# Attention scores and projection as three rounded products on halves, with ScalarE and VectorE reordered and a rounded gated bias

**Profiler page.** One profiled execution on the slowest core, in us unless ns is written; L12 is line 12 of the kernel. 1 busy time (PEld: TensorE's weight loads), 2 busy tenths in 40 slices (PEclk: granted clock), 3 DMA queues, 4 the chain that ended last, 5 costly groups with the idle time before them and its releaser, 6 DMA issues. The chain is left out here.

```text
span 860.5 us, 19957 instructions
## 1 busy us (share of the span) xinstructions
PE 781.8 (91%) x5634; PEld 575.7 (67%) x5634; DVE 581.1 (68%) x1454; ACT 469.1 (55%) x1096; POOL 220.2 (26%) x342
## 2 busy tenths in 40 slices
PE   6989555899999993999999999999969999999996
PEld 3769555678888871444454444444439999999996
DVE  1886888288888881455555555555555888888886
ACT  4871544356666651555555555555545565555553
POOL 3451744012222234211111111111121232232322
PEclk9999655799999995999999999999998999999999
DMA  9920234212111114222222221222200111111111
GB/s 179 200 28 2 69 88 101 69 28 48 47 46 47 46 48 103 67 61 58 74 61 56 76 60 55 74 64 55 64 15 20 28 29 37 27 27 37 27 28 36
DMA packets 109183, 49.14 MB, mean 57 GB/s; under 512 B 92855, under 2 KB 108299, under 8 KB 109148
## 3 DMA queue, kind: packets, MB, share of 16 engines
q1 hardware_dynamic: 108548, 48.61, 24.4%
q10 hardware_dynamic: 312, 0.08, 0.1%
q0 software_dynamic: 288, 0.02, 0.0%
HBM read 29.01 MB, written 13.37 MB: 49 GB/s over the span
## 5 line engine op out<-in xcount | busy, mean ns | idle before, releaser
L1372 ACT ACTIVATE attn<-at_scores 96x768 f32<-96x768 f32 x128 | 96.3, 802 | 37.9 <-PE at_scores L1296 37.9
L104 POOL TENSOR_TENSOR ln_variance<-ln_power,norm_consts 96x4 f32<-96x4 f32 x64 | 16.1, 252 | 370.6 <-DVE ln_power L98 370.6
L1410 DVE COPY xm<-at_xm 128x384 f32<-128x384 f32 x64 | 35.7, 558 | 105.7 <-PE at_xm L1282 105.7
L1296 PE MATMUL at_scores<-xm,x_scored 64*96 64x384 f32 x512 | 99.4, 507 | 3.4 <-issue 2.7
L1303 PE MATMUL at_ax<-attn,x_tokens 96*64 96x384 f32 x512 | 95.3, 493 | 0.0
L1414 DVE COPY attn_x<-at_ax 128x384 f32<-128x384 f32 x128 | 70.8, 555 | 34.6 <-PE at_ax L1303 31.2
L1130 DVE TENSOR_TENSOR gated<-hidden,ex_gate 128x384 f32<-128x384 f32 x128 | 68.8, 550 | 27.0 <-ACT hidden L1093 15.1
L1611 PE MATMUL la_y<-down_low,hidden_high 128*128 128x256 f32 (+1 forms) x384 | 83.1, 298 | 0.0
L1611 PE MATMUL la_y<-down_high,hidden_high 128*128 128x256 f32 (+1 forms) x384 | 78.3, 286 | 0.4 <-DVE chosen_output L1752 0.4
L1611 PE MATMUL la_y<-down_high,hidden_low 128*128 128x256 f32 (+1 forms) x384 | 78.0, 285 | 0.0
L1093 ACT ACTIVATE hidden<-ex_up,up_bias 128x384 f32<-128x384 f32 x128 | 69.1, 578 | 6.2 <-PE ex_up L1007 4.3
(11 more groups left out here) (187 smaller groups left out, 1729.9 us busy)
## 6 DMA issues: line engine op xcount, KB each, us to landing
x_projected<-xt_dram SPq DMA_DIRECT2D x64, 96.0 KB, 2.4
x_scored<-xt_dram SPq DMA_DIRECT2D x64, 96.0 KB, 2.4
image<-in_x SPq DMA_DIRECT2D x8, 441.0 KB
xs<-ln_high SPq DMA_DIRECT2D x32, 96.0 KB, 2.3
xs<-ln_low SPq DMA_DIRECT2D x32, 96.0 KB, 2.3
xn_dram<-ln_out SPq DMA_DIRECT2D x32, 96.0 KB, 1.7
xt_dram<-ln_turned SPq DMA_DIRECT2D x64, 48.0 KB, 2.0
x_tokens<-xn_dram SPq DMA_DIRECT2D x32, 96.0 KB, 2.0
```

The lines of the kernel that those rows point to most:

```text
L1296: last = nc.tensor.matmul(ps_s[b % 2][0:T, bank(s)], x[q][side(s), b * T:(b + 1) * T], mv, start=True, stop=True)
L1372: nc.scalar.activation(attn[b][:, :].rearrange("p (s n) -> p s n", s=2), ps_s[b % 2][0:T, :].rearrange("p (s n) -> p s n", s=2)[:, :, 0:CH ...
L1410: nc.vector.tensor_copy(m[q][:, k * GT:(k + 1) * GT], ps_m[:, bank(0)]).then_inc(even_copied, 1)
```

**Old kernel.**

| | before |
|---|---|
| median time of 3 runs | 864.51 us (864.3 to 864.61) |
| profiled execution: time, span | 862.32 us, 860.5 us |
| TensorE (PE) busy | 781.8 us, 91% |
| VectorE (DVE) busy | 581.1 us, 68% |
| ScalarE (ACT) busy | 469.1 us, 55% |
| GpSimd (POOL) busy | 220.2 us, 26% |
| granted TensorE clock, mean | 0.941 of full speed |
| PE, DVE, ACT busy in 480 to 600 us (attention) | 118.65, 69.02, 69.15 of 120 us |
| PE, DVE, ACT busy in 225 to 355 us (experts, then the start of attention) | 113.04, 86.31, 70.96 of 130 us |

**Reference program.**

```python
h = h + _L0_ffn_ref(_layernorm(h), router_w, w1, b1, w2, b2)   # out += combine[:, e] * (gelu(x @ w1[e] + b1[e]) @ w2[e] + b2[e])
h = h + _L1_attn_ref(_layernorm(h), Wq, Wk, Wv, Wo)
# attention, 8 heads, F = 64
q, k, v = (x @ W for W in (Wq, Wk, Wv))
attn = sigmoid(einsum('bifh,bjfh->bijh', q, k) * sqrt(F))
out = relu(einsum('bijh,bjfh->bifh', attn, v).reshape(b * s, f * h) @ Wo)
```

**Change tried.** In attention, each tile of inputs is loaded once and split by GpSimd into a rounded high part and a rest. Projection and scores become three rounded products each (high by high, high by low, low by high). Of a projected bank ScalarE makes the rounded high part and VectorE the rest, where each copied every second bank before. On ScalarE, `norm_square` and the fourth sigmoid move back; on VectorE, `norm_centre` moves behind two copies and `split_low` ahead. The loops turn four groups at a time. The first two tiles are loaded and split in the experts stage, the loads of the last layer's weights move into its loop, and their splits on GpSimd into the first groups of attention. The gated bias of the experts becomes rounded, with the gates at 16 more partition rows, and moves into `residual`.

```diff
# attention, TensorE
 def project(g, r, p, edge):
-    pe.wait_ge(even_copied, n); pe.wait_ge(odd_copied, n)
-    for s in range(2):
-        matmul(ps_m[:, bank(s)], P["score"][side(s), ...], xp[q][side(s), :], start=True, stop=True)
+    pe.wait_ge(xm_low, n * 2)
+    for i, (w, x) in enumerate(((score_high, xh[r]), (score_low, xh[r]), (score_high, xl[r]))):
+        for s in range(2):
+            matmul(ps_m[:, bank(s)], w[side(s), ...], x[side(s), :], start=(i == 0), stop=(i == 2))
 def scores(g, r, b, edge):
-    for s in range(2):
-        matmul(ps_s[b % 2][0:T, bank(s)], x[q][side(s), ...], mv, start=True, stop=True)
+    for i, (x, m) in enumerate(((xh[r], mh[q]), (xh[r], ml[q]), (xl[r], mh[q]))):
+        for s in range(2):
+            matmul(ps_s[b % 2][0:T, bank(s)], x[side(s), ...], mv, start=(i == 0), stop=(i == 2))
# attention, ScalarE: order of the body
-weigh 0, weigh 1, copy_odd 0, norm_square, split_high, weigh 2, weigh 3, copy_odd 1, copy of attn_sum, copy of xs
+weigh 0, weigh 1, round_projected 0 (2 banks), split_high, weigh 2, norm_square, round_projected 1 (2 banks),
+copy of attn_sum, weigh 3, copy of xs
# attention, VectorE: order of the body
-norm_scale, norm_sum, copy_even 0, norm_centre, keep 2, keep 3, copy_even 1, norm_power, split_low, keep 0, keep 1, h
+norm_scale, norm_sum, rest_projected 0 (2 banks), keep 2, keep 3, norm_centre, split_low,
+rest_projected 1 (2 banks), norm_power, keep 0, keep 1, h
# attention, GpSimd, for the group two ahead
+def split_x(nc, pool, P, g, r):
+    tensor_tensor(xh[r], x, one.to_broadcast([128, GT]), ALU.mult)
+    tensor_tensor(xl[r], x, xh[r], ALU.subtract)
# experts
 def residual(g, r, edge):
     matmul(ps_down[:, 0:GH], stack_ident, of_half(x, 1), start=True, ...)
+    matmul(ps_down[:, 0:GH], down_bias, of_half(gate[r], 1), ...)              # rounded
     matmul(ps_down[0:D, 0:GH], stack_ident[:, D:2 * D], of_half(x, 0), ...)
+    matmul(ps_down[0:D, 0:GH], down_bias[:, D:2 * D], of_half(gate[r], 0), ...)  # rounded
 def down(g, r, edge):
-    for s in range(2):
-        matmul(ps_down[side(s), 0:GH], down_bias, of_half(gate[r].bitcast(F32), s), ...)
+# SyncE at the edges NG - 2 and NG - 1: load_x of tiles 0 and 1; GpSimd: split_x; late_loads at edge 5
```

More of the change, by code:

```diff
@@ L26 @@
 RING = 4
-WEIGHT_LOADS = 19
+WEIGHT_LOADS = 21
+GATE_COPY = 32
 HID = 256
@@ L192, in tokens @@
         ident_loaded = sem("ident_loaded")
-        images = [sem(f"image_loaded{k}") for k in range(NC)]
+        images = [sem(f"image_loaded{k}") for k in range(4)]
         text = [sem(f"text_loaded{k}") for k in range(NC)]
@@ L237, in tokens @@
                      A["L0_ffn_w2"].rearrange("(k two) f c -> (two f) k c", two=2)),
-                    (P["up_bias"][:, :], A["L0_ffn_b1"].rearrange("(k two) f -> (two f) k", two=2)),
-                    (P["down_bias"][0:NE, :], A["L0_ffn_b2"]), (P["down_bias"][NE:2 * NE, :], A["L0_ffn_b2"])]
+                    (P["up_bias"][:, :], A["L0_ffn_b1"].rearrange("(k two) f -> (two f) k", two=2))]
+        weights += [(P["bias_raw"][at + i * NE:at + (i + 1) * NE, D:2 * D], A["L0_ffn_b2"]) for at in (0, GATE_COPY) for i in range(2)]
         assert len(weights) == WEIGHT_LOADS
@@ L248, in load @@
                     sp.dma_start(x[k % 4][:, :].rearrange("p (b c) -> p b c", b=CB),
-                                 A["x"][k * CB:(k + 1) * CB, 0].rearrange("b r c -> r b c")).then_inc(images[k], 16)
+                                 A["x"][k * CB:(k + 1) * CB, 0].rearrange("b r c -> r b c")).then_inc(images[k % 4], 16)
                     if k == 0:
@@ L294, in filter_rows @@
                 def filter_rows(k):
-                    pe.wait_ge(images[k], 16)
+                    pe.wait_ge(images[k % 4], 16 * (k // 4 + 1))
                     if k >= 2:
@@ L961, in load @@
                         sp.wait_ge(downed, g - (RING - 1))
[L962 to L965, removed]
+                    for at in (0, GATE_COPY):
+                        for i in range(2):
+                            sp.dma_start(gate[r][at + i * NE:at + (i + 1) * NE, :].bitcast(F32),
+                                         P["gates"][i, bass.ds(g, 1)].rearrange("o e b t -> (o e) (b t)")
+                                         ).then_inc(gate_loaded[r], 16)
                 def body(g, r, edge):
@@ L987, in body @@
                                          ).then_inc(xt_stored[q], 16)
+                    if edge in AHEAD:
+                        t = edge - AHEAD[0]
+                        sp.wait_ge(xt_stored[t], 32)
+                        load_x(sp, P, t, t)
                     if edge == 5:
@@ L990, in body @@
                             sp.wait_ge(P["gates_stored"][k], 64)
+                        with nc.allow_non_contiguous_dma(reason="a few small transposed weights"):
+                            for dst, raw in late_loads(A, P):
+                                sp.dma_start(dst, raw).then_inc(P["late_loaded"], 16)
                 run_rings(sp, body, *RUN)
-                with nc.allow_non_contiguous_dma(reason="a few small transposed weights"):
-                    for dst, raw in late_loads(A, P):
-                        sp.dma_start(dst, raw).then_inc(P["late_loaded"], 16)
                 for i in range(2):
@@ L1173, in _ @@
                     nc.gpsimd.memset(t[:, :].bitcast(F32), 0.0).then_inc(gate_cleared, 1)
+                nc.gpsimd.memset(P["one"][:, :], 1.0).then_inc(score_split, 1)
+                nc.gpsimd.tensor_copy(P["score_high"][:, :], P["score"][:, :]).then_inc(score_split, 1)
+                pool.wait_ge(score_split, 2)
+                nc.gpsimd.tensor_tensor(P["score_low"][:, :], P["score"][:, :], P["score_high"][:, :].bitcast(F32),
+                                        ALU.subtract)
                 def body(g, r, edge):
@@ L1193, in late_loads, with load_x @@
     return loads
+def load_x(sp, P, g, q):
+    for s in range(2):
+        sp.dma_start(P["x_raw"][q][s * D:(s + 1) * D, :], P["xt_dram"][:, bass.ds(g * GT, GT)]
+                     ).then_inc(P["x_loaded"][q], 16)
+def split_x(nc, pool, P, g, r):
+    (xh, xl), x = P["x_parts"], P["x_raw"][r % 2]
+    pool.wait_ge(P["x_loaded"][r % 2], nth_of_parity(g, r % 2) * 32)
+    nc.gpsimd.tensor_tensor(xh[r][:, :], x, P["one"][:, :].to_broadcast([128, GT]), ALU.mult).then_inc(P["x_high"], 1)
+    pool.wait_ge(P["x_high"], g + 1)
+    nc.gpsimd.tensor_tensor(xl[r][:, :], x, xh[r][:, :].bitcast(F32), ALU.subtract).then_inc(P["x_low"], 1)
 def attention(nc, sb, pb, sem, A, P):
@@ L1206, in attention @@
         xn = [scratch(f"ln4_out{i}", [T, GB * D]) for i in range(2)]
-        xp = [scratch(f"x_projected{i}", [128, GT]) for i in range(2)]
-        x = [scratch(f"x_scored{i}", [128, GT]) for i in range(2)]
+        x = P["x_raw"]
+        xh, xl = P["x_parts"]
         xt = [scratch(f"x_tokens{i}", [T, GB * D]) for i in range(2)]
-        m = [scratch(f"xm{i}", [128, CH * GT]) for i in range(2)]
+        mh, ml = ([scratch(f"xm_{n}{i}", [128, CH * GT], F32R) for i in range(2)] for n in ("high", "low"))
         attn = [scratch(f"attn{i}", [T, HEADS * T]) for i in range(GB)]
@@ L1216, in attention @@
         ps_x = [pb(f"at_ax{i}", [128, 512]) for i in range(2)]
-        xp_loaded = [sem(f"at_xp_loaded{i}") for i in range(2)]
-        x_loaded = [sem(f"at_x_loaded{i}") for i in range(2)]
+        x_loaded = P["x_loaded"]
+        tokens_loaded = [sem(f"at_tokens_loaded{i}") for i in range(2)]
+        x_low = P["x_low"]
         projected = sem("at_xm_projected")
-        even_copied = sem("at_xm_even_copied")
-        odd_copied = sem("at_xm_odd_copied")
+        xm_high = sem("at_xm_high")
+        xm_low = sem("at_xm_low")
         scored = sem("at_scored")
@@ L1245, in _, with body @@
             def _(sp):
[L1246 to L1249, removed]
-                        for s in range(2):
-                            sp.dma_start(xp[1 - q][side(s), :], P["xt_dram"][:, bass.ds((g + 1) * GT, GT)]
-                                         ).then_inc(xp_loaded[1 - q], 16)
+                def body(g, r, edge):
+                    q = r % 2
+                    if at_least(edge, -2, 2) and within(edge, -2):
+                        sp.wait_ge(x_low, g + 1)
+                        load_x(sp, P, g + 2, q)
                     if within(edge, 0):
                         if at_least(edge, 0, 2):
-                            sp.wait_ge(scored, (g - 1) * GB)
                             sp.wait_ge(applied, (g - 1) * GB)
-                        for s in range(2):
-                            sp.dma_start(x[q][side(s), :], P["xt_dram"][:, bass.ds(g * GT, GT)]
-                                         ).then_inc(x_loaded[q], 16)
                         sp.dma_start(xt[q][:, :], P["xn_dram"][:, bass.ds(g * GB * D, GB * D)]
-                                     ).then_inc(x_loaded[q], 16)
+                                     ).then_inc(tokens_loaded[q], 16)
```

(122 more changed lines are left out.)

87 lines of the change are left out of this document (53 added, 34 removed).

**After the run.** Change in run time: -3.6%.

The changed kernel takes 832.95 us (median of 4 runs, 831.55 to 836.03) against 864.4 us before in the same runs: a ratio of 0.9642, with a 95% interval of 0.9614 to 0.967. The forecast of 853 us had the direction, and its range of 836 to 864 missed the time. The profiled execution took 832.38 us, with a span of 830.2 us.

A forecast was written before the change was run, and what follows sets the result against it. The prediction took TensorE to set attention's pace before, and the ScalarE and VectorE chain to bound it after the change. From 864.5 us it took 6 in attention and 5 at the boundary: 853.5, forecast as 853 us, between 836 and 864.

The forecast's parts named there:

- What TensorE saves: Attention: three rounded products take 0.52 us a pair, not 0.68; six pairs save about 1 us a group, 30 in all.
- the length of the chain through ScalarE and VectorE: Attention: passes of 0.4 to 0.6 us make a loop of 8.7 to 9.1 us, so only about 6 us gained.
- the loop closes on TensorE alone: Attention: if nothing but TensorE holds the loop, 8.2 us a group and a kernel near 832 us.
- the chain was a danger: Attention: ScalarE and VectorE chain closes at 9.6 us, costing 15 us over 32 groups: 874 us; chance of slower 0.14.
- The gated bias: Experts: rounded it costs perhaps 0.2 us less, but stands ahead of the last two up products; counted as nothing.
- The boundary: Experts to attention: early loads and splits remove about half of TensorE's 10.8 us wait for the first tile, 5 us.

**Why the prediction was wrong.**

The direction was right; the size, 853 us forecast and 832.95 measured, was not. The main cause of the gain is that three rounded products on halves cost TensorE less than one f32 product, and that the new orders of ScalarE and VectorE let attention run at TensorE's shorter pace: from the first to the last score product it takes 263.3 us instead of 287.0. Both halves are shown: with one f32 product put back in projection and scores the kernel took 855.8 us, and with the two engines' old orders put back 860.4 us. The two losses, 22.9 and 27.4 us, are not to be added, since either bound alone takes the gain away.

**What TensorE saves: right in kind, counted too high.** The prediction counted 0.52 us for three rounded products of a pair instead of 0.68, so 1 us less for a group of four images. With one f32 product put back and all else kept, a group took 9.09 us instead of 8.38, so 0.71 us, or 22.7 us in 32 groups. Rounded products follow one another by 0.17 us, as read, but the first of a block takes 0.25. The pace of 8.2 us a group that the prediction named for TensorE alone came out as 8.38. An f32 pair of score products takes 0.68 us from start to start, four times the 0.17 of a rounded pair. The Trainium skill, "FP8 and Floating Point Precision", section TensorE Precision Notes, says that true FP32 makes four passes through the array. The traces agree with this in the ratio.

**The step that failed: the length of the chain through ScalarE and VectorE.** The prediction added up passes of 0.4 to 0.6 us, came to 8.7 to 9.1 us a group, and so counted 6 us of gain where attention gave 23.7. With the third product left out, which frees 1.05 us of TensorE a group, the group fell to 8.16 us and the kernel to 823.95: so the chain closes at 8.16 there, and in the changed kernel it fits into TensorE's 8.38. The sum fits durations where starts count. In the changed kernel the way leads through two sigmoids, two roundings, a subtraction, two copies, centring, square, two roundings, a subtraction and the norm's power to the end of the third copy, for which the turn of the normed tokens waits. The durations of these passes sum to 2 x 0.80 + 2 x 0.48 + 0.55 + 2 x 0.55 + 0.41 + 0.42 + 2 x 0.48 + 0.55 + 0.41 + 0.55 = 7.5 us. In the trace that way takes 6.87 us (488.38 to 495.25). With 0.90 us from the first scores to the first sigmoid (487.48 to 488.38) and 0.61 us from the copy to the next scores (495.25 to 495.86), the durations give 9.0 us, inside the forecast, and the starts 8.38. Two subtractions of 0.553 us take 1.02 us together, two sigmoids of 0.803 us 1.50, and the first subtraction starts 0.52 us after the first of two roundings, beside the second. So two passes of VectorE of 0.55 us start 0.47 us apart. The Trainium skill, "VectorE: DVE Perf Modes", section The DRAIN you can't avoid, says that the next operation does not start until the pipe is empty, and that one that is not held starts earlier. The trace agrees with the second part, as far as these two passes show.

**A near hit that was partly luck.** The prediction also said that the kernel would be near 832 us if the loop closes on TensorE alone. Its own terms, 30 us in attention and 5 at the boundary, make that 829.5 us; the spans give 23.7 and 1.1 us, and 5.3 in the experts, which it counted as nothing.

**That the chain was a danger: right in kind.** With both old orders the same products ran at 9.44 us a group, over the 9.24 of the kernel before. ScalarE's square then waits for the centring and two sigmoids wait behind it. The fourth sigmoid ahead of the square alone cost 6.7 us, and VectorE's old order alone 2.5 us, which the times alone do not set apart from noise. So most of the 27.4 us hangs on the square's place ahead of the third sigmoid, or on the parts acting together; which of these was not tried.

**The gated bias: counted as nothing, worth 9.2 us.** The prediction held that the bias, moved ahead of the last up products, would delay VectorE as much as it saves. With the bias back in f32 the kernel took 842.2 us, and a group of the experts 4.77 us instead of 4.52. VectorE's chain had room. From the first to the last gate-spread product the change gained only 5.3 us, though the rounded bias saves 7.8 there (151.8 us with f32, 144.0 with rounded products): with the gates loaded twice, TensorE waits once for them, for 1.54 us, which is part of the difference; the rest is open.

**The boundary: 5 us counted, 1.1 us found.** The wait of 10.8 us for the first tile is gone, but the drain of the experts grew: TensorE's waits for VectorE there went from 4.2 to 9.1 us. The waits of the changed kernel from 311 to 337 us, in total, times and longest:

```profile
PE ex_misc L1080 <- DVE h L1173: 5.6, 2, 3.4
PE at_xm L1320 <- PEq L971: 3.6, 1, 3.6
PE ex_misc L1080 <- DVE ln_out L114: 3.5, 2, 1.9
...
PE at_xm L1320 <- DVE xm_low L1453: 1.6, 1, 1.6
```

The early splits run on GpSimd there ahead of the norm's variance and root (1.9 us a tile, 313.27 to 315.18 for the first), VectorE waits for GpSimd, and TensorE for VectorE. The second row is the wait at the end of the experts (L971 opens their block). Then the second projection waits 1.6 us for a rounding and a subtraction, and the first scores as long. From the last gate-spread product to the first projection the time fell from 22.9 to 20.5 us, and to the first score from 27.5 to 26.4. The early loading and splitting was not undone in a run of its own, so its part is read from the trace and not shown.

**What to carry to other kernels.**

Measure a chain across engines by the starts of its passes, not by their durations. Here fourteen passes whose durations sum to 7.5 us took 6.87, and these 0.6 us a group decided between 6 and 24 us of gain in attention. Where one engine gets cheaper and others get work for it, the order on the others has to be looked at again: the same products with the old orders made attention slower than before (291.5 against 287.0 us). A short pass that waits at the head of its engine's list makes everything behind it late: with the old orders ScalarE idles 1.04 us before a square of 0.42 us, and two sigmoids and a rounding stand behind it.

**What the runs showed of the hardware.**

VectorE's scaling of the norm, 0.42 us in the kernel before, takes 0.80 to 0.97 us in attention of the changed kernel, where it runs beside GpSimd's splits; in the same kernel, at the boundary, it takes 0.42 us with no split beside it (321.23). The timeline:

```profile
496.11 0.82 POOL L1233 TENSOR_TENSOR x_high<-wk_raw,one 128x384 fp32r<-128x384 f32 x1
...
496.24 0.97 DVE L114 SCALAR_TENSOR_TENSOR ln_out<-ln_centred,ln_rstd 96x256 f32<-96x256 f32 x1
```

It starts 0.13 us after the split and ends 0.28 us after it (497.21, 496.93). The Trainium skill, "SBUF — State Buffer", section SBUF: two separate sides, says that an operation of VectorE with two SBUF inputs and one of GpSimd that reads SBUF take a shared pair of ports in turn, and that the later one is blocked. The trace agrees, with 0.4 to 0.55 us of delay in a group. The sum over `h` behind it, with one input, stays at 0.40 us beside the second split (497.14, the split from 497.01 to 498.09). And the turn of the loop cost 0.28 us each second group before (9.38 against 9.10 us) and 0.09 us each fourth group after (8.47 against 8.38).
